# A two-layer sequence kernel: the first layer's result is stored in the output and the second layer's rows are added to it by scatters; some steps before that are reordered

### Which function is being tuned?

```python
def _L0_ffn_ref(x, W_base, b_base, W_router, A, B):
    ...
    base = xf @ W_base.T + b_base
    logits = xf @ W_router.T
    rw, sel = jax.lax.top_k(logits, TOP_K)
    ...
    lora = jnp.einsum('ter,te,eor->to', h, w, B) * SCALING
    return (base + lora).reshape(bs, seq, -1)

def _L1_cond_ref(u, length, log_dt, C, log_A_real, A_imag, D):
    ...
    y = jnp.fft.irfft(u_f * k_f, n=n)[..., :Lq]
    y = y + u_m * D[:, None]
    return y * mask[:, None, :]

def _L1_ffn_ref(x, up, down, perm):
    ...
    t = x.reshape(b * l, Dm)
    t = t[:, perm]
    t = t.reshape(b * l, h, d)
    t = jnp.einsum('bhd,hdm->bhm', t, up)
    t = jax.nn.gelu(t, approximate=False)
    t = jnp.einsum('bhm,hmd->bhd', t, down)
    t = t.reshape(b * l, h * d)
    t = t[:, unperm]
    ...

x = x + _L0_ffn_ref(_L0_cond_ref(x, ...), ...)
x = x + _L1_ffn_ref(_L1_cond_ref(x, ...), ...)
```

### Which lines change?

x1 is stored straight to the output instead of a scratch tensor. The eight gathers of x1 rows are gone; `heads_out` copies the product out of PSUM instead of adding x1, and the eight scatters add to what the output holds. Before the first scatter GpSimd waits for all stores of x1, and VectorE waits for them before it first writes where `u` was.

The reordering: the skip product of `kernel_lags` writes the one lag column per channel that isn't zero, from `d_sb`, and the row of zeros that fed it is gone; `linear_lora` uses both products of the high part ahead of the one with the low part; the low products of the first four channels' convolutions are split into those that need no last block (`conv_ahead_lo`) and one that does; `turned(0)` is split around `second(1)`; one more step of `linear_base` goes ahead of `second`; some VectorE and ScalarE steps change places. Declarations of semaphores are left out of the diff.

```diff
@@ -77,7 +77,7 @@
 
     k_rev = nc.dram_tensor("k_rev", [C, 2, KLEN], F16, kind="Internal")
     y_rows = [nc.dram_tensor(f"y_rows{q}", [T, CPQ * B], F32, kind="Internal") for q in range(NQ)]
-    x1_rows = nc.dram_tensor("x1_rows", [NA, T, TOKA], F32, kind="Internal")
+    out_all = out.rearrange("a t g h b -> a t (g h b)")
     out_rows = out.rearrange("a t g h b -> (a t) (g h b)")
 
     with ExitStack() as ctx:
@@ -185,7 +185,6 @@
         pick = tables[:, 0:2 * NA * 2 * P].rearrange("p (n k q) -> p n k q", n=2 * NA, k=2)
         skip_at = sb("skip_at", [1, NI])
         d_sb = sb("d_sb", [1, C])
-        skip_row = tables[0:1, 2880:2880 + C * NJ].rearrange("p (h j) -> p h j", j=NJ)
         k_half = ph[0:NI, C // 2:C, :].rearrange("p h l -> p (h l)").bitcast(F16).rearrange(
             "p (two h j) -> p h two j", two=2, j=NJ)
         warm = c0_hi[:, 1, 0, :]
...
...
...
@@ -428,7 +426,7 @@
                     wait_result(sp, g, i)
                 for a in range(NA):
                     tok = slice(CPA * BPT * g, CPA * BPT * (g + 1))
-                    sp.dma_start(x1_rows[a, :, tok].rearrange("(k p) n -> p k n", p=P),
+                    sp.dma_start(out_all[a, :, tok].rearrange("(k p) n -> p k n", p=P),
                                  u[:, g % 2, :, CPA * a:CPA * (a + 1), :].rearrange("p k h b -> p k (h b)")).then_inc(s_res[g], 16)
 
             load_steps(0)
@@ -605,30 +603,21 @@
                         out=heads_in(q, j), out_offset=None, in_=y_rows[q][:, :],
                         in_offset=bass.IndirectOffsetOnAxis(ap=yrow_sb[:, j:j + 1], axis=0)).then_inc(s_yg[HQ * q + j], 16)
 
-            def gather_x1(a):
-
-                if a == 0:
-                    pool.wait_ge(s_ul, NT * KC)
-                    for g in range(NT):
-                        pool.wait_ge(s_res[g], 32)
-                for j in range(HQ):
-                    nc.gpsimd.indirect_dma_start(
-                        out=ot(a, j), out_offset=None, in_=x1_rows[:, :, :].rearrange("a t n -> (a t) n"),
-                        in_offset=bass.IndirectOffsetOnAxis(ap=orow_sb[:, a, j:j + 1], axis=0)).then_inc(s_xr[HQ * a + j], 16)
-
             def put_rows(a):
                 for j in range(HQ):
                     pool.wait_ge(s_oe, HQ * (2 * a + 1) + j + 1 + (a == NA - 1 and j == HQ - 1))
                     nc.gpsimd.indirect_dma_start(
                         out=out_rows, out_offset=bass.IndirectOffsetOnAxis(ap=orow_sb[:, a, j:j + 1], axis=0),
-                        in_=ot(a, j), in_offset=None).then_inc(s_out, 16)
+                        in_=ot(a, j), in_offset=None, compute_op=ALU.add).then_inc(s_out, 16)
 
             gather(0)
-            gather_x1(0)
             gather(1)
             gather(2)
-            gather_x1(1)
             gather(3)
+            pool.wait_ge(s_ul, NT * KC - 1)
+            pool.wait_ge(s_ull, 1)
+            for g in range(NT):
+                pool.wait_ge(s_res[g], 32)
             for a in range(NA):
                 put_rows(a)
             pool.wait_ge(s_out, 16 * NA * HQ)
@@ -697,10 +686,10 @@
             for m in range(2):
                 for r in range(4):
                     gelu(m, r)
-            for n in range(2):
-                cond_hi(n)
+            cond_hi(0)
             act.wait_ge(s_ar, 16)
             nc.scalar.copy(ar_hi[:, :, :], ar_t).then_inc(s_wh, 1)
+            cond_hi(1)
             act.wait_ge(s_wb, 16)
             nc.scalar.copy(wb_hi[:, 0:2, :], wb_t[:, 0:2]).then_inc(s_wh, 1)
             for n in range(2, 4):
@@ -774,7 +763,6 @@
             V.memset(warm, 0.0).then_inc(s_wz, 1)
             V.memset(skip_at[:, 0:NI - 1], 0.0)
             V.memset(skip_at[:, NI - 1:NI], 1.0)
-            link(V.memset(skip_row[:, :, :], 0.0))
             for i, v in enumerate((1.0, float(NJ))):
                 V.memset(stride_re[C * i:C * (i + 1), :], -v)
                 V.memset(stride_im[C * i:C * (i + 1), :], (1.0, -1.0)[i] * v)
@@ -956,9 +944,6 @@
                 V.tensor_copy(powers[:, :, 2, :, NI - 1], bank[0][:, 2 * C:3 * C].rearrange("p (c h) -> p c h", c=2)).then_inc(s_kf, 1)
             def kernel_upper():
 
-                dve.wait_ge(s_skd, 16)
-                V.tensor_copy(skip_row[:, :, NJ - 1], d_sb[:, :])
-                square(3)
                 z = squares[:, 4]
                 times(powers[:, 0, 0], powers[:, 1, 0], powers[:, :, 1], z[:, 0, 0:CH], z[:, 1, 0:CH], (CH, NI)).then_inc(s_kt, 1)
 
@@ -996,7 +981,7 @@
                 picked_weights(n).then_inc(s_wa, 1)
             picked(2, 4)
             V.tensor_scalar(quad_hot[:, :], quad_iota[:, :], quad_of_p[:, 0:1], None, ALU.is_equal)
-            V.tensor_scalar(cmask[:, :], sc_w[:, NG:2 * NG], chan_of_p[:, 0:1], None, ALU.is_gt).then_inc(s_cm, 1)
+            V.tensor_scalar(cmask[:, :], sc_w[:, NG:2 * NG], chan_of_p[:, 0:1], None, ALU.is_gt)
             dve.wait_ge(s_bm, 1)
             V.tensor_copy(bias_h[:, :], bank[4][:, 0:B // 2]).then_inc(s_bh, 1)
             dve.wait_ge(s_kin, 32)
@@ -1015,8 +1000,8 @@
             cond_masked(1)
             for n in range(4, 6):
                 weights(n)
+            steps_mask(3)
             cond_lo(0)
-            steps_mask(3)
             cond_masked(2)
             cond_masked(3)
             cond_lo(1)
@@ -1042,9 +1027,13 @@
                 if g == 0:
                     for n in range(6, 8):
                         weights(n)
-                for j in range(2):
-                    cond_lo(2 * m + j)
+                if g < 2:
+                    for j in range(2):
+                        cond_lo(2 * m + j)
                 route_weights(g)
+                if g == 2:
+                    for j in range(2):
+                        cond_lo(2 * m + j)
                 if g == 0:
                     for n in range(6, 8):
                         steps_mask(n)
@@ -1098,8 +1087,9 @@
                     square(1)
                 if g == 1:
                     doubled(3)
+                    square(3)
+                if g == 2:
                     set_rows()
-                if g == 2:
                     dve.wait_ge(s_clen, 16)
                     V.tensor_tensor(lmask[:, :, :], rstep_of[:, :].unsqueeze(2).broadcast_to([P, KC, B]),
                                     clen_sb[:, :].unsqueeze(1).broadcast_to([P, KC, B]), ALU.is_lt)
@@ -1112,7 +1102,7 @@
             last = BPT * (NT - 1)
             dve.wait_ge(s_uf, NT * KC)
             V.tensor_tensor(u_lo[:, KC - 1, :, last:B], u[:, (NT - 1) % 2, KC - 1], u_hi[:, KC - 1, :, last:B],
-                            ALU.subtract).then_inc(s_ul, 1)
+                            ALU.subtract).then_inc(s_ull, 1)
 
             def conv_out(n):
 
@@ -1127,11 +1117,9 @@
             def heads_out(m):
 
                 a, half, j = m // (2 * HQ), m // HQ % 2, m % HQ
-                if half == 0:
-                    dve.wait_ge(s_xr[HQ * a + j], 16)
                 dve.wait_ge(s_od, m + 1)
                 v = ot(a, j).rearrange("p (g h b) -> p h g b", g=NT, h=CPA)[:, CPQ * half:CPQ * (half + 1)]
-                V.tensor_tensor(v, ps_o[m % 2][:, :].rearrange("p (h g b) -> p h g b", h=CPQ, g=NT), v, ALU.add).then_inc(s_oe, 1)
+                V.tensor_copy(v, ps_o[m % 2][:, :].rearrange("p (h g b) -> p h g b", h=CPQ, g=NT)).then_inc(s_oe, 1)
 
             def heads_split(u):
 
@@ -1146,6 +1134,8 @@
             V.tensor_tensor(up_lo, up_sb[:, :, :], up_hi, ALU.subtract).then_inc(s_upl, 1)
             for n in range(EARLY // 2 - 1):
                 conv_out(n)
+            for g in range(NT):
+                dve.wait_ge(s_res[g], 32)
             for n in range(HQ):
                 heads_split(n)
                 conv_out(EARLY // 2 - 1 + n)
@@ -1166,7 +1156,7 @@
                 dve.wait_ge(s_od, UNITS + part)
                 v = ot(NA - 1, HQ - 1).rearrange("p (g h b) -> p h g b", g=NT, h=CPA)
                 v = v[:, CPQ + CPQ // 2 * part:CPQ + CPQ // 2 * (part + 1)]
-                V.tensor_tensor(v, last_half(part)[:, :].rearrange("p (h g b) -> p h g b", h=CPQ // 2, g=NT), v, ALU.add).then_inc(s_oe, 1)
+                V.tensor_copy(v, last_half(part)[:, :].rearrange("p (h g b) -> p h g b", h=CPQ // 2, g=NT)).then_inc(s_oe, 1)
 
         @block.tensor
         def _(pe):
@@ -1209,9 +1199,9 @@
                                   start=True, stop=True)
                     last.then_inc(s_hu, 1)
 
-            def turned(m):
-
-                for j in range(2):
+            def turned(m, js=(0, 1)):
+
+                for j in js:
                     pe.wait_ge(s_ct, 2 * m + j + 1)
                     for k in range(KC):
                         last = nc.tensor.transpose(cond_banks(m)[2 + j][:, P * k:P * (k + 1)], c_t[:, j, P * k:P * (k + 1)], ident[:, :])
@@ -1260,10 +1250,12 @@
             def linear_lora(g, i):
 
                 if i == 0:
-                    wait_freed(pe, f"hw{g}")
+                    pe.wait_ge(s_hwt, g + 1)
```

(37 more changed lines are left out.)

### What did one profiled run look like?

One profiled execution on the slowest core, in us unless ns is written; L12 is line 12 of the kernel. 1 busy time (PEld: TensorE's weight loads), 2 busy tenths in 40 slices (PEclk: granted clock), 3 DMA queues, 4 the chain that ended last, 5 costly groups with the idle time before them and its releaser, 6 DMA issues.

```text
span 178.4 us, 4229 instructions
## 1 busy us (share of the span) xinstructions
PE 161.3 (90%) x1668; PEld 85.8 (48%) x1668; DVE 126.2 (71%) x328; ACT 80.4 (45%) x120; POOL 78.9 (44%) x116
## 2 busy tenths in 40 slices
PE   7967999999999999999999998999999998989810
PEld 2524744356444265436367545999775541112100
DVE  5888999998999979894457553534666579888510
ACT  0498983550626146203731133000075449999900
POOL 3478987889300160200062015002777177773440
PEclk9999999999999999999999999999999999999985
DMA  2849799902560005530499999994999978999470
GB/s 89 216 129 393 273 397 376 159 2 70 184 237 6 0 0 184 148 146 7 107 289 360 363 381 347 357 374 150 293 332 343 398 224 284 354 343 371 169 312 0
DMA packets 32179, 40.90 MB, mean 229 GB/s; under 512 B 6592, under 2 KB 24160, under 8 KB 32160
## 3 DMA queue, kind: packets, MB, share of 16 engines
q1 hardware_dynamic: 27464, 27.55, 47.0%
q0 software_dynamic: 3968, 12.98, 20.6%
q10 hardware_dynamic: 728, 0.10, 0.4%
HBM read 27.96 MB, written 12.66 MB: 228 GB/s over the span
## 4 chain that ended last, share of the span: by engine, by line
PE 61%; DVE 13%; DMA 9%; POOL 5%; issue 4%; ACT 3%; ACTq 1%; DVEq 0%
PE duo L1257 19%; PE duo L1415 8%; PE duo L1266 6%; DMA y_rows<-wb 6%; PE duo L1208 4%; PE duo L1232 4%; PE duo L1217 4%; DMA turns<-y_rows,yrow_sb 4%; PE duo L1196 4%; PE duo L1304 3%; PE duo L1436 2%; POOL ph L604 2%; POOL tables L615 2%; DVE tables L933 2%; ACT hid L756 2%
## 5 line engine op out<-in xcount | busy, mean ns | idle before, releaser
L756 ACT ACTIVATE hid<-duo 128x1024 f32<-128x1024 f32 x31 | 30.1, 1021 | 27.2 <-PE duo L1436 26.2
L1257 PE MATMUL duo<-c_hi,wb 128*128 128x512 f16 x128 | 41.5, 379 | 0.0
L581 POOL TENSOR_TENSOR u_lo<-u,u_hi 128x512 bf16<-128x512 f32 x15 | 17.1, 1158 | 51.0 <-ACT u_hi L678 51.0
L652 ACT ACTIVATE hid<-duo,bias_h 128x512 f32<-128x512 f32 x32 | 19.6, 690 | 18.4 <-PE duo L1196 18.4
L1257 PE MATMUL duo<-c_lo,wb 128*128 128x512 bf16 x64 | 24.3, 379 | 0.0
L1257 PEld LDWEIGHTS duo<-c_hi,wb 128*128 128x128 f16 (+1 forms) x128 | 12.5, 98 | 16.5 <-issue 3.4
L678 ACT CAST u_hi<-u 128x512 f16<-128x512 f32 x16 | 9.7, 624 | 15.4 <-DVE u L979 15.3
L979 DVE SCALAR_TENSOR_TENSOR u<-duo,bb_col,u 128x512 f32<-128x512 f32 x16 | 11.4, 743 | 7.4 <-PE duo L1266 7.4
L1447 PE MATMUL duo<-hid,down_sb 128*32 128x512 f32 x120 | 16.0, 605 | 0.0
L1436 PE MATMUL duo<-tmask,c_t 32*128 32x512 f16 (+1 forms) x192 | 13.2, 377 | 2.7 <-ACT hid L756 1.8
L496 POOL DMA_INDIRECT w_raw<-in_w_sess,row_w x12 | 12.2, 1018 | 7.1 <-DVE row_w L805 4.0
(11 more groups left out here) (217 smaller groups left out, 312.8 us busy)
## 6 DMA issues: line engine op xcount, KB each, us to landing
x_sb<-in_x SPq DMA_DIRECT2D x16, 256.0 KB, 6.0
u<-in_x_steps SPq DMA_DIRECT2D x4, 1024.0 KB, 5.4
x_rows<-u SPq DMA_DIRECT2D x8, 512.0 KB, 5.8
x_sb<-k_rev SPq DMA_DIRECT2D x16, 256.0 KB, 5.8
toep<-k_rev SPq DMA_DIRECT2D x8, 256.0 KB, 5.0
y_rows<-c_hi SPq DMA_DIRECT2D x4, 512.0 KB, 5.8
toep<-in_w_base_t SPq DMA_DIRECT2D x1, 1024.0 KB, 5.4
ph<-k_rev SPq DMA_DIRECT2D x4, 256.0 KB, 5.9
```

The costliest lines, as they stand in the source:

```text
L581: nc.gpsimd.tensor_tensor(u_lo[:, i, :, b], u[:, g % 2, i], u_hi[:, i, :, b], ALU.subtract).then_inc(s_ul, 1)
L652: nc.scalar.activation(hid0[:, (4 * m + r) % 8, :], cond_banks(m)[r][:, :], ACT.Gelu, bias=bias_h[:, 4 * m + r:4 * m + r + 1]).then_inc(s_ ...
L756: nc.scalar.activation(hid1[:, 2 * v % 8:2 * v % 8 + 2, :], ps_u(v)[:, :, :], ACT.Gelu).then_inc(s_ug, 1)
L1257: mm(acc[:, :], w[:, k, P * i:P * (i + 1)], c[:, g % 2, k, :], start=(k == 0 and w is wb_hi and c is c0_hi), stop=False, skip_group_check= ...
```

### What were the times without the change?

| what | value |
|---|---|
| median of 3 runs | 182.01 us (181.29 to 182.24) |
| the profiled execution's own time | 180.25 us |
| its span (first to last instruction) | 178.4 us |
| TensorE busy | 161.3 us, 90% of the span |
| VectorE busy | 126.2 us, 71% |
| ScalarE busy | 80.4 us, 45% |
| GpSimd busy | 78.9 us, 44% |
| chain that ended last | TensorE 61%, VectorE 13%, DMA 9%, GpSimd 5%, issue 4%, ScalarE 3% |
| granted TensorE clock, mean | 0.983 |
| gathers and scatters (software queue) | 12.98 MB, 20.6% of 16 DMA engines' span |

### What was predicted before the run?

TensorE was taken to bound the kernel until the convolutions end, then ScalarE. Gains of 1.7, 0.5 and 0.6 us made 2.8; less 1.0 for the tail, about 1.9 us net: 180.1 us, range 177.3 to 183.2.

### Did it help?

Slower: a run takes 1.2% more time than it did.

The changed kernel takes 184.22 us (182.82 to 185.78, six runs) against 181.65 us for the kernel before (181.15 to 182.24, six runs), both medians; the ratio is 1.0116 with a 95% interval of 1.0068 to 1.0164. One execution of the changed kernel (185.78 us), one with plain scatters (180.53 us) and one with only the last scatter adding (184.32 us) fell into a slower state, which the medians have and the ratios leave out. The profiled execution took 184.13 us, its span is 182.3 us.

A forecast was written before the change was run, and what follows sets the result against it.

The forecast's parts named there:

- the tail: Behind the last scatter's issue: an adding scatter takes twice a plain one's 1.3 us; 1 us more at the end.
- The path that was described as the danger: At the end: adding scatters cost 4 us each, the last four queue, tail grows some 5 us, time 184.5 us.
- The gain ahead of the tail: In the matmul stream up to the convolutions: three terms, 1.7, 0.5 and 0.6 us, sum 2.8 us.
- The skip product: Matmuls on the chain of waits: writing 16 columns instead of 512 takes 0.1 us for 1.81, gain 1.7 us.
- the low-rank products' new order: Three matmuls wait 0.70 us for VectorE's low part of turned weights; two now go ahead, gain 0.5 us.
- The split low products of the convolution: First four channels: three of each four low matmuls go ahead into TensorE's wait, gain 0.6 us.
- The eight missing gathers: GpSimd, issues of 0.94 us: bring little by themselves, since ScalarE runs 19 gelus without pause and earlier rows wait.

### Why was the prediction wrong?

**The main cause.** The kernel became slower because its last four scatters, once they add, take longer on the DMA engines than the time between them, and nothing is left behind which to hide the queue. The change as a whole made the time 1.0116 of what it was, 2.1 us more. With the same scatters overwriting instead of adding (x1 is then missing from the output), and all else as in the changed kernel, it took 178.15 us, 0.979 of the kernel before. So the adding costs 6 us and everything else in the change gains 3.9.

**The step that failed** is the tail, the term for what happens behind the last issue. The prediction took a plain scatter of 0.52 MB for 1.3 us of all engines, an adding one for twice that, and then set 1 us against the gain for the longer last transfer and the queue together. The first two numbers were near: a plain one ran at 393 GB/s with a DMA share of 0.95 (in the kernel with the reordering alone), which makes 0.52 MB x 0.95 / 393 GB/s = 1.27 us, and the adding ones at 185 GB/s with a share of 1.00, 2.8 us. The sum of them was not done: the extra of one transfer alone, 1.3 us by the prediction's own numbers, is more than the 1 us it set. The last four are issued 1.85 to 2.05 us apart. ScalarE's two gelus for a head unit set that pace (2 x 1.02 us), except for the last, which follows as soon as GpSimd's 1.55 us for the issue before it are over. A transfer of 2.8 us thus falls behind by about 0.8 us each time, 2.4 us in three steps. The last transfer itself is 1.5 us longer and its issue 0.6 us. That makes 4.5 us. By the traces the time from the last issue's start to the moment the engines go quiet grew from 3.0 us (171.03 to 174.0) to 7.9 us (170.32 to 178.2), by 4.9. Another 0.45 us is lost ahead of that start, which follows ScalarE's end by 1.91 us where it was 1.46; together that is 5.4 of the 6 us. With the prediction's own 2.6 us per transfer, its spacing of 2 us and no longer issue, the same sum gives 1.8 + 1.3 = 3.1 us, already more than the 2.8 us it counted as gained. (Its last subtraction, 2.8 less 1.0, gives 1.8 us and not 1.9; that changes nothing.)

**Where the loss stands.** The position of an adding scatter decides its price. When only the first four of the eight added, the time was that of plain scatters (178.47 us): they start at 152 us, while ScalarE has 16 us of gelus left, and the engines catch up. When only the last added, it was 181.63 us, with an adding transfer of 3.3 us and nothing ahead of it. When all but the last added, it was 183.9 us. The two parts, 3.9 us for the last alone and 6.3 us for the seven ahead of it, do not add up to the 6 us of all eight: behind a queue, whether the last one adds made no difference that the intervals resolve. Only the last four adding was not run; that they alone are the loss rests on the run with the first four and on the trace of the changed kernel, in which the engines are idle from 166.0 to 166.5 us, between the two halves.

**The path that was described as the danger** was the right one, at another size: the prediction let the last four queue, the tail grow by some 5 us and the kernel end at 184.5 us if an adding scatter cost three times a plain one, 4 us. The tail grew by 4.9 us and the kernel ended at 184.22, but with 2.8 us each. That the two times agree is luck: by the sum above, 4 us each would be about 6 us of queue and 2.7 us for the last one. The queue forms as soon as a transfer is longer than the 2 us between issues.

**The gain ahead of the tail** was forecast as 2.8 us. With the reordering alone and the old gathers and plain scatters the kernel took 179.38 us, 2.4 us less than before (1.4 to 3.3 by the interval), so the size was near. The traces show only about half of it, and the terms came out unevenly in them:

- The skip product was rightly sized: 1.81 us of matmuls became 0.19 us on the chain.
- The 0.5 us of the low-rank products' new order did not last. They start 0.75 us earlier (58.11 for 58.86 us), but VectorE holds most of the chain from there to 73.8 us, and the group of twelve matmuls that follows starts at 75.14 us for 75.17.
- The split low products of the convolution were forecast at 0.6 us and brought about 0.3: the main run of convolutions starts at 111.34 for 113.34 us, 2.0 us earlier, of which 1.6 is the skip product.
- Half of these 2.0 us is given back: the first head unit needs gathered rows, which land at 126.26 us, and VectorE splits them until 127.56 us, so its matmuls wait 1.25 us (0.28 before). ScalarE ends 1.2 us earlier in these two traces, at 168.41 for 169.57 us.

The traced execution of the kernel before (180.25 us) was 1.4 us under that kernel's median. Where its other executions spend this time no trace shows, so how much of the agreement with 2.8 us is luck stays open.

**The eight missing gathers** were said to bring little by themselves. With the reordering alone the ratio was 0.987, with plain scatters and no gathers 0.979, with the first four adding 0.982. The differences are 1.5 and 0.9 us; the intervals overlap, so such a gain is likely but not shown.

**Read and write.** The Trainium skill, page "DMA: Bandwidth & Descriptors", section "Rules for kernel authors", says that an accumulating transfer reads its destination and writes it later. The traces fit this, if the byte counts leave the reading out: the engines are full at 185 GB/s where plain scatters reach 393, and the HBM read total fell by the 4.2 MB of the gathers (27.96 to 23.77 MB) without the adds' reads appearing in it. That the reading is what makes the transfer longer was not tried by itself.

### What carries over to other kernels?

Here an adding scatter took the place of a gather that was hidden, and paid for it with a longer transfer at the end of the kernel. So compare its transfer time with the spacing of the issues: if it is longer, each one adds the difference to the tail, and the last adds its whole extra. Adding was free where later work covered it: with only the first four scatters adding, the ratio was 0.982, with none 0.979. Read a transfer's cost from the DMA share beside the GB/s, since bytes alone made this kernel look lighter.

### What did the runs show of the hardware?

- Adding scatters of 128 rows of 4 KB ran at 185 GB/s with the DMA engines full (the changed kernel, 172 to 178.2 us); a plain one ran at 393 GB/s with a share of 0.95 (the reordering alone, 172 to 173 us).
- An adding scatter alone on the engines took 3.3 us (172.44 to 175.70 us, only the last one adding): in its first 0.6 us the engines were busy and only 66 KB were counted.
- GpSimd took 1.55 to 1.74 us to issue an adding scatter in these traces, 0.95 to 1.14 us for a plain one.
- In both kernels the span goes on for about 4 us after the last bytes (174.0 to 178.4 us before, 178.2 to 182.3 us after).
